# An eight-core transformer kernel: loads, weight pieces and a broadcast step of layer 0 put in another order

## The chip, the cores and the metric

One Trainium2 chip, all 8 NeuronCores, one launch. Each core runs the same program on its own copy of the inputs and nothing passes between cores. TensorE (PE in the profile) does the matrix products into PSUM, VectorE (DVE), ScalarE (ACT) and GpSimd (POOL) do the elementwise work, and SyncE (SP) issues the DMAs. The metric is the time in microseconds on the device of the slowest of the 8 cores.

## The reference, cut to what matters

Two layers over T = 2048 tokens of D = 256 numbers, in float32. Both read a layer norm of their input, and both add attention and a feed-forward part to it.

```python
xn = _layernorm(x)
# layer 0: linear attention over 16 heads, and a gated feed-forward part of 1024 hidden units
qp, kp = elu(xn @ q_w.T + q_b) + 1, elu(xn @ k_w.T + k_b) + 1
kv = einsum('bhsd,bhse->bhde', kp, v)
z  = einsum('bhsd,bhd->bhs', qp, kp.sum(tokens))
attn = einsum('bhsd,bhde->bhse', qp, kv) / (z + 1e-6)
h = silu(xn @ w_gate) * (xn @ w_up)
h_sparse = h with the two largest |h| of each group of four kept
x = x + attn @ o_w.T + o_b + h_sparse @ w_down
xn = _layernorm(x)
# layer 1: causal softmax attention, 16 heads of 128; 16 experts, the best 4 of the best 2 groups, and a shared one
x = x + softmax(q k / sqrt(128) + mask) v @ Wo + bo + experts(xn) + shared(xn)
```

## The kernel before

**Precision.** Every float32 operand of a large product is held as two parts, a high part (fp32r, rounded by ScalarE) and a low part (what is left, subtracted by VectorE or GpSimd), and a product is three matmuls, high·high, high·low and low·high (PARTS). So each operand needs a pass on ScalarE (`..._hi`) and one on VectorE or GpSimd (`..._lo`) before TensorE can read it.

**Layer 0** (`layer0`) is computed in full on every core, in four chunks of 512 tokens (n = 0 to 3). The order on each engine is written out by hand; engines are tied by semaphores only.

- *Front.* For each chunk: `statistics`, `root` (Sqrt on ScalarE), `scale`, `norm` give the normed rows; `turn(n)` transposes them (L297); `input_hi/lo` split them; `queries(n)` (L310) and `keys(n)` (L322) are projected; `query_parts`, `query_exp`, `query_features` and `key_bias`, `key_exp`, `key_features` make elu + 1; `key_token_sum(n)` adds up products of keys and tokens. Weights come as pieces of the array w0 through three staging slots, PIECES[k]: SP's `w_load(k)`, `weights_hi(k)` on ScalarE, `weights_lo(k)` on GpSimd (the first on VectorE). Piece 1 is the key and value weights together, 1024 columns. Chunks 2 and 3 of x come as one load and share their `statistics` and `root`.
- *Stage 0.* `gate_up(0, 0..7)` (L366, 12 matmuls each) make the hidden units of chunk 0, two PSUM banks each. Among them stand the sums of the attention: `key_sum`, `values`, `denominators`, `outer_weights`. `zr` is the reciprocal of the denominators of all four chunks (VectorE, 128x512), split by ScalarE and GpSimd. `spread(n)` (L452, 4 matmuls) broadcasts the reciprocals of chunk n over the head's columns into two banks, and `divide(n)` (L891) multiplies the queries by them. All four spreads stand in stage 0.
- *Chunk loop.* For n = 1 to 3 TensorE does `gate_up(n, 0..2)`, `project(n-1)`, `gate_up(n, 3)`, `down(n-1, 1)` (L386), `gate_up(n, 4..7)`, `second_turn(n-1)` (L460), `down(n, 0)`, `second_queries(n-1)`. VectorE's steps: `member` (the product gate * up, L853), `compare` (L858), `count`, `keep` (the two-of-four choice), `kept_lo` (L886), `second_sums` (L901: adds the sums in PSUM to acc, then statistics), `second_scale`, `divided_lo`.
- *Banks.* The list `uses` gives each gate_up, spread, turn, query and key step one of three pairs of banks in turn, (6, 4, 2). `bank_free` makes TensorE wait for the reader of the step three places earlier in this list: for a gate_up that is its `member`, for a spread its `divide`.
- *Tail.* After chunk 3: `project(3)`, `key_fold(k, s)` for k = 0 to 3 (L485: the keys' weights of 4 heads, folded with own queries), `down(3, 1)`, `second_turn(3)`, `second_queries(3)`, then `first_scores`. Key weights come by `wk_load(k)`, through two staging places, then `key_weights_hi(k)` (L641) and `key_weights_lo(k)` (GpSimd). `own_rows(n)` copies the core's own rows of chunk n (four DMAs) after `second_sums(n)`. `key_hi/lo(h)` empty the banks of the key folds.

**Layer 1** (`attention_and_outputs`) begins with its own block, after every engine has left layer 0. Each core takes 256 rows, in 17 steps of scores, softmax, transposes and values, then weights and experts. It is the larger part of the time and is changed only at its start: `scores(0, c)` writes four banks in turn and adds a mask (`czb`, `idb`) made from the loaded table `causal`.

## Time and profile before

| | |
|---|---|
| time, median of 3 runs | 626.48 us (625.02 to 627.02) |
| the profiled execution: its time, its span | 626.43 us, 624.7 us on core 4 (other cores 614.4 to 624.0) |
| TensorE busy | 561.3 us, 90% |
| VectorE busy | 381.8 us, 61% |
| ScalarE busy | 292.6 us, 47% |
| GpSimd busy | 132.0 us, 21% |
| mean granted clock, core 4 | 0.970 |

The span runs from the first to the last instruction on the slowest core; about 1.8 us of the time lie around it. Times in rows are counted from the start of the span. The granted clock is TensorE's, as a share of 2.4 GHz: 1.00 is 2.4, 0.50 is 1.2. An engine's idle time is shown in brackets in front of the instruction that ended it, with what released it.

### The profile page before, as it was taken

The numbers are of one execution on the slowest core, as the hardware profiler recorded it, in microseconds if no ns is written. First come the engines' busy times: TensorE is split into PE (matmuls) and PEld (weight loads), VectorE is DVE, ScalarE is ACT, GpSimd is POOL, SyncE is SP. The second block draws the span as 40 slices with busy tenths as digits, with TensorE's granted clock in tenths as the row PEclk, the third lists the DMA queues.
The fourth block names the chain that finished last, engine by engine and source line by source line (L and its number), as shares of the span: only waits on it lengthen the run. The fifth ranks groups of instructions, "written<-read, shape, count | busy, mean of one in ns | idle before, by whom it ended". The sixth has DMA issues, their size and how long they took to land.

```text
span 624.7 us, 9571 instructions; the slowest of 8 cores (614.4 to 624.7 us)
## 1 busy us (share of the span) xinstructions
PE 561.3 (90%) x3686; PEld 504.3 (81%) x3686; DVE 381.8 (61%) x713; ACT 292.6 (47%) x549; POOL 132.0 (21%) x70
## 2 busy tenths in 40 slices
PE   4599969999999997568999999999999999998786
PEld 3498847888978976556999999999989999997786
DVE  3875288798688789344355455443444443448886
ACT  2577224355465274064345444533444444664552
POOL 0349520000000002036411000000000000597662
PEclk9799987999999999779899999999999999999999
DMA  8421000000010010203001000000001000547672
GB/s 196 149 84 35 2 0 1 0 6 1 0 39 2 1 38 1 71 1 105 26 18 50 2 1 1 2 1 1 1 3 35 1 1 1 181 134 197 160 192 67
DMA packets 13904, 28.20 MB, mean 45 GB/s; under 512 B 2449, under 2 KB 7202, under 8 KB 13730
## 3 DMA queue, kind: packets, MB, share of 16 engines
q1 hardware_dynamic: 13858, 27.58, 16.0%
q8 instruction: 30, 0.49, 0.3%
q14 instruction: 16, 0.13, 0.1%
...
## 4 chain that ended last, share of the span: by engine, by line
PE 40%; DVE 4%; DMA 3%; issue 3%; ACT 3%; POOL 1%; SPq 0%; DVEq 0%; ACTq 0%; POOLq 0%
PE ps L1310 16%; PE ps L1277 15%; PE ps L1298 5%; DVE qp_f L1788 3%; DMA qp_f<-in_wexp 2%; PE ps L1318 1%; DMA estg<-in_wexp 1%; ACT w0h L1494 1%; PE ps L1369 1%; POOL w0l L1596 1%; DVE qp_f L1783 1%; PE ps L1355 1%; PE ps L1391 1%; ACT qp_f L1504 0%; DMA cT<-in_causal 0%
## 5 line engine op out<-in xcount | busy, mean ns | idle before, releaser
L1603 DVE TENSOR_REDUCE mx<-ps 128x1 f32<-128x1024 f32 (+7 forms) x48 | 42.5, 910 | 107.5 <-PE ps L1277 100.3
L1596 POOL TENSOR_TENSOR w0l<-estg,w0h 128x768 fp32r<-128x768 f32 (+1 forms) x19 | 40.2, 2132 | 234.6 <-ACT w0h L1494 234.6
L1310 PE MATMUL ps<-room_r,w0h 128*128 128x256 f32 x272 | 78.2, 288 | 0.0
L1310 PE MATMUL ps<-room_r,w0l 128*128 128x256 f32 x272 | 76.9, 283 | 0.0
L1310 PE MATMUL ps<-acc_r,w0h 128*128 128x256 f32 x272 | 76.9, 283 | 0.0
L1467 ACT ACTIVATE w0h<-ps 128x512 fp32r<-128x512 f32 x68 | 37.3, 596 | 63.0 <-PE ps L1298 62.8
L1460 ACT ACTIVATE qp_f<-ps,nb 128x1024 f32<-128x1024 f32 (+7 forms) x48 | 41.1, 864 | 39.4 <-DVE nb L1613 33.5
L366 PE MATMUL ps<-xTh,w0h 128*128 128x512 f32 x128 | 52.1, 407 | 6.2 <-DVE room_f L853 6.2
L1633 DVE TENSOR_TENSOR w0l<-ps,w0h 128x512 fp32r<-128x512 f32 x68 | 43.8, 684 | 15.3 <-ACT w0h L1467 15.3
L1310 PEld LDWEIGHTS ps<-room_r,w0h 128*128 128x128 f32 x272 | 52.2, 192 | 0.0
L1310 PEld LDWEIGHTS ps<-acc_r,w0h 128*128 128x128 f32 x272 | 52.1, 191 | 0.0
L386 PE MATMUL ps<-w0h,room_r 128*128 128x256 f32 x256 | 49.2, 290 | 3.2 <-DVE room_r L886 3.2
L1310 PEld LDWEIGHTS ps<-room_r,w0l 128*128 128x128 f32 x272 | 52.0, 191 | 0.0
L1277 PE MATMUL ps<-xTh,room_r 128*128 128x512 f32 (+2 forms) x160 | 50.9, 377 | 0.0
L366 PE MATMUL ps<-xTl,w0h 128*128 128x512 f32 x128 | 50.9, 398 | 0.0
L366 PE MATMUL ps<-xTh,w0l 128*128 128x512 f32 x128 | 50.8, 397 | 0.0
L386 PEld LDWEIGHTS ps<-w0h,room_r 128*128 128x128 f32 x256 | 41.7, 197 | 3.9 <-issue 3.7
L774 POOL TENSOR_TENSOR hh_r<-hh_f,hh_r 128x1024 fp32r<-128x1024 f32 x2 | 5.6, 2780 | 168.2 <-ACT hh_r L641 168.2
L1391 PE MATMUL ps<-xoh,w0h 128*128 128x256 f32 x100 | 29.3, 293 | 10.0 <-ACT w0h L1494 7.8
L1298 PE MATMUL ps<-ident,qp_f 128*128 128x128 f32 x272 | 36.5, 277 | 0.7 <-DVE w0l L1633 0.6
L386 PE MATMUL ps<-w0l,room_r 128*128 128x256 f32 x128 | 36.9, 288 | 0.0
L1298 PEld LDWEIGHTS ps<-ident,qp_f 128*128 128x128 f32 x272 | 31.9, 142 | 4.5 <-issue 1.3
...
## 6 DMA issues: line engine op xcount, KB each, us to landing
...
room_f<-in_w SPq DMA_DIRECT2D x7, 512.0 KB, 3.8
estg<-in_wv SPq DMA_DIRECT2D x4, 512.0 KB, 6.4
estg<-in_wo SPq DMA_DIRECT2D x4, 512.0 KB, 5.4
...
ksum_f<-in_wk SPq DMA_DIRECT2D x2, 512.0 KB, 4.8
```

Source lines behind the costliest of these rows:

```text
L366: e = nc.tensor.matmul(ps[:, pair("gate", n, i) + g, :], w[a][:, o:o + P], x[b][:, k, cols(n)], start=c == 0, stop=c == 5)
L386: e = nc.tensor.matmul(ps[:, t // 2, (t % 2) * D:(t % 2 + 1) * D], hs[a][:, j, t * P:(t + 1) * P], w[b][:, o:o + D], start=s == 0 and t % ...
L1277: e = nc.tensor.matmul(flat(a, a + w), place(qk[x], j, g)[:, k, :], xT[y][:, k, tok:tok + w], start=n == 0, stop=n == 5 and not ends, skip ...
L1298: e = nc.tensor.transpose(ps[:, turned(c), k * P:(k + 1) * P], pr[i % 2][:, t * P:(t + 1) * P], ident[:])
L1310: e = nc.tensor.matmul(ps[:, 6 + u % 2, 0:D], pt[a][:, t, :], xn[b][:, t - at, :], start=t == at and k == 0, stop=t == at + j and k == 2)
L1391: e = nc.tensor.matmul(ps[:, bank(u), z * OWN:(z + 1) * OWN], ring[a][u % RING][:, c + k * P:c + (k + 1) * P], xo[b][:, k, :], start=i == ...
L1460: nc.scalar.activation(pr[i % 2][:, a:b], flat(a, b), ACT.Exp, bias=nb[:, i % 2, k:k + 1], scale=SCALE, accum_out=rs[:, i, x:x + 1]).then_ ...
L1467: nc.scalar.activation(pth[:, c * TC:(c + 1) * TC, :], ps[:, turned(c), :].rearrange("p (t x) -> p t x", x=P), ACT.Copy).then_inc(pt_hi, 1)
L1596: nc.gpsimd.tensor_tensor(b, staged(k), a.bitcast(F32), ALU.subtract).then_inc(w_lo, 1)
L1603: nc.vector.tensor_reduce(mx[:, i % 2, x:x + 1], flat(a, b), AX.X, ALU.max).then_inc(mx_rdy, 1)
L1633: nc.vector.tensor_tensor(ptl[:, c * TC:(c + 1) * TC, :], ps[:, turned(c), :].rearrange("p (t x) -> p t x", x=P), pth[:, c * TC:(c + 1) * ...
L1788: nc.vector.tensor_tensor(h, h, cst[:, u % CSLOTS, :], ALU.mult).then_inc(hc_rdy, 1)
```

## The change

The diff is long; these are its parts.

1. *x.* Chunk 1 of x is loaded before the biases and before weight piece 1, and chunks 2 and 3 in two loads, with statistics, root and scale of their own; chunk 3's `root` stands behind `weights_hi(2)`. The key and value weights are two pieces of 512 columns (ten pieces in all), their bias two loads. VectorE makes the low parts of pieces 0 and 1, GpSimd those of 2 to 9. `magnitude(0, 0)` waits for all ten low parts (before: five).
2. *Spread.* `spread(0)` stands after `gate_up(0, 7)`, and for n of 1 to 3 `spread(n)` after `gate_up(n, 4)`, with its `divide(n)` after `member(n, 5)`; in `uses` it now stands between gates 4 and 5 of its chunk. In stage 0 the reciprocal moves behind `member(0, 6)`, and its low part from GpSimd to VectorE. `compare(1)` and `count(1)` surround `divide(0)`.
3. *Key weights.* `wk_load(2)` is issued before `own_rows(3)`, once `key_fold(0)` is done. `key_weights_hi(0)` stands inside chunk 3, the low part of piece 1 goes to VectorE. `down(3, 1)` stands before `key_fold(1, 0)`, and `root(3)` on ScalarE after four `key_hi` instead of six.
4. *Tables.* `causal` is loaded in layer 0, into the place of the bias `bo`, and `czb` and `idb` are made in the tail. Two one-element activations into `spare` bring in ScalarE's Sqrt and Exp tables.
5. *Scores.* `first_scores` makes both banks of the first half and the mask, after `second_turn(3)`; `scores(0, c)` in layer 1 begins at c = 2.

```diff
...
-            if n == 0 and i in (5, 6):
-                uses.append(("spread", i - 5, 0))
-        if n == 0:
-            uses += [("spread", 2, 0), ("spread", 3, 0)]
-        else:
+            if i == (4 if n else 7):
+                uses.append(("spread", n, 0))
+        if n:
...
                 sp.dma_start(ident[:], d["ident"]).then_inc(id_in, 16)
                 w_load(0)
+                x_load(TC, 2 * TC, 2)
                 sp.dma_start(bqc[:], d["bq0"]).then_inc(b_in, 16)
                 w_load(1)
-                sp.dma_start(bkv[:], d["bkv0"].partition_broadcast(P)).then_inc(b_in, 16)
-                x_load(TC, 2 * TC, 2)
-                x_load(2 * TC, NT, 3)
+                sp.dma_start(bkv[:, 0:D], d["bkv0"][0:D].partition_broadcast(P)).then_inc(b_in, 16)
+                x_load(2 * TC, 3 * TC, 3)
+                x_load(3 * TC, NT, 4)
                 w_load(2)
+                sp.dma_start(bkv[:, D:2 * D], d["bkv0"][D:2 * D].partition_broadcast(P)).then_inc(c_in, 16)
+                w_load(3)
...
+                sp.wait_ge(bo_add, NCH)
+                sp.dma_start(causal, d["causal"]).then_inc(causal_in, 16)
...
                 wk_load(0)
+                sp.wait_ge(qk_ps, HW)
+                wk_load(2)
                 own_rows(L)
-                for k in (2, 3):
-                    sp.wait_ge(qk_ps, (k - 1) * HW)
-                    wk_load(k)
+                sp.wait_ge(qk_ps, 2 * HW)
+                wk_load(3)
...
+                gate_up(0, 6)
+                gate_up(0, 7)
                 spread(0)
-                gate_up(0, 6)
-                spread(1)
-                gate_up(0, 7)
-                spread(2)
-                spread(3)
                 down(0, 0)
...
-                    for i in range(4, NI0):
+                    gate_up(n, 4)
+                    spread(n)
+                    for i in range(5, NI0):
...
                 key_fold(0, 0)
                 key_fold(0, 1)
+                down(L, 1)
                 key_fold(1, 0)
-                down(L, 1)
                 key_fold(1, 1)
                 key_fold(2, 0)
                 key_fold(2, 1)
                 second_turn(L)
+                pe.wait_ge(o_add, NCH)
+                pe.wait_ge(qk_lo, NH // 2)
+                pe.wait_ge(m["c_bf"], 2)
+                first_scores(nc, m)
                 second_queries(L)
                 key_fold(L, 0)
                 key_fold(L, 1)
-                pe.wait_ge(o_add, NCH)
-                pe.wait_ge(qk_lo, NH // 2)
-                first_scores(nc, m)
...
-                root(2 * TC, NT, 2)
+                root(2 * TC, 3 * TC, 2)
                 query_exp(0)
+                key_exp(0)
                 weights_hi(2)
-                key_exp(0)
+                root(3 * TC, NT, 3)
...
                 magnitude(0, 2)
+                magnitude(0, 3)
                 act.wait_ge(z_ps, 2)
                 nc.scalar.activation(zr[:], ps[:, 1, :], ACT.Identity, bias=eps[:, 0:1]).then_inc(z_eps, 1)
-                magnitude(0, 3)
                 act.wait_ge(mo_ps, 1)
                 nc.scalar.activation(moh.rearrange("p k o -> p (k o)"), ps[:, 0, :], ACT.Copy).then_inc(mo_hi, 1)
-                act.wait_ge(z_rdy, 1)
-                nc.scalar.activation(zrh, zr[:], ACT.Copy).then_inc(zr_hi, 1)
                 silu(0, 4)
                 silu(0, 5)
                 kept_hi(0, 0)
                 magnitude(0, 4)
                 silu(0, 6)
                 magnitude(0, 5)
+                magnitude(0, 6)
+                act.wait_ge(z_rdy, 1)
+                nc.scalar.activation(zrh, zr[:], ACT.Copy).then_inc(zr_hi, 1)
+                silu(0, 7)
+                magnitude(0, 7)
                 divided_hi(0)
-                silu(0, 7)
-                magnitude(0, 6)
...
-                    divided_hi(n)
                     kept_hi(n, 0)
                     silu(n, 4)
-                    root((n - 1) * TC, n * TC, n + 2)
+                    root((n - 1) * TC, n * TC, n + 3)
                     silu(n, 5)
                     second_normed(n - 1)
                     magnitude(n, 4)
                     silu(n, 6)
+                    divided_hi(n)
                     magnitude(n, 5)
+                    if n == L:
+                        key_weights_hi(0)
                     silu(n, 7)
                     magnitude(n, 6)
                     turned_hi(n - 1)
                     magnitude(n, 7)
-                key_weights_hi(0)
                 query_hi(L - 1)
                 key_weights_hi(1)
                 kept_hi(L, 1)
-                for h in range(6):
+                act.wait_ge(causal_in, 16)
+                nc.scalar.activation(czb[:], causal, ACT.Copy).then_inc(m["c_bf"], 1)
+                nc.scalar.activation(idb[:], ident[:], ACT.Copy).then_inc(m["c_bf"], 1)
+                nc.scalar.activation(spare[:], eps[:], ACT.Sqrt)
+                for h in range(4):
                     key_hi(h)
                 key_weights_hi(2)
-                root(L * TC, NT, NCH + 2)
-                key_hi(6)
-                key_hi(7)
+                root(L * TC, NT, NCH + 3)
+                key_hi(4)
+                key_hi(5)
                 second_normed(L)
-                for h in range(8, 12):
+                nc.scalar.activation(spare[:], eps[:], ACT.Exp)
+                for h in range(6, 12):
                     key_hi(h)
                 turned_hi(L)
                 key_weights_hi(3)
...
-                pool.wait_ge(zr_hi, 1)
-                nc.gpsimd.tensor_tensor(zrl, zr[:], zrh.bitcast(F32), ALU.subtract).then_inc(zr_lo, 1)
                 pool.wait_ge(wq_hi, 1)
                 nc.gpsimd.tensor_tensor(wq[1], wqst, wq[0].bitcast(F32), ALU.subtract).then_inc(wq_lo, 1)
-                for k in range(NCH):
-                    key_weights_lo(k)
+                key_weights_lo(0)
+                pool.wait_ge(wk_lo, 2)
+                key_weights_lo(2)
+                key_weights_lo(3)
...
+                def weights_lo(k):
+                    a, b = PIECES[k]
+                    dve.wait_ge(w_hi, k + 1)
+                    nc.vector.tensor_tensor(wl[:, a:b], stg[k % STG][:, 0:b - a], wh[:, a:b].bitcast(F32), ALU.subtract).then_inc(w_lo, 1)
...
-                dve.wait_ge(w_hi, 1)
-                nc.vector.tensor_tensor(wl[:, OFF_Q:OFF_KV], stg[0][:, 0:OFF_KV], wh[:, OFF_Q:OFF_KV].bitcast(F32), ALU.subtract).then_inc(w_lo, 1)
+                weights_lo(0)
                 input_lo(0)
                 dve.wait_ge(x_in[2], 16)
                 statistics(TC, 2 * TC, 1)
+                scale(TC, 2 * TC, 1)
+                norm(1)
+                dve.wait_ge(w_lo, 1)
+                weights_lo(1)
                 dve.wait_ge(b_in, 32)
                 nc.vector.tensor_scalar(nbq[:], bqc[:], -1.0, None, ALU.mult).then_inc(bq_rdy, 1)
                 nc.vector.tensor_scalar(bq1[:], bqc[:], 1.0, None, ALU.add).then_inc(bq_rdy, 1)
+                dve.wait_ge(x_in[3], 16)
+                statistics(2 * TC, 3 * TC, 2)
+                input_lo(1)
+                scale(2 * TC, 3 * TC, 2)
                 dve.wait_ge(bq_rdy, 2)
-                scale(TC, 2 * TC, 1)
-                norm(1)
-                dve.wait_ge(x_in[3], 16)
-                statistics(2 * TC, NT, 2)
-                input_lo(1)
-                scale(2 * TC, NT, 2)
                 query_features(0)
                 key_bias(0)
                 norm(2)
+                dve.wait_ge(x_in[4], 16)
+                statistics(3 * TC, NT, 3)
                 key_features(0)
+                scale(3 * TC, NT, 3)
...
-                dve.wait_ge(z_eps, 1)
-                nc.vector.reciprocal(zr[:], zr[:]).then_inc(z_rdy, 1)
                 compare(0)
+                member(0, 4)
+                count(0)
+                keep(0)
+                member(0, 5)
                 dve.wait_ge(mo_hi, 1)
                 nc.vector.tensor_tensor(mol.rearrange("p k o -> p (k o)"), ps[:, 0, :], moh.rearrange("p k o -> p (k o)").bitcast(F32),
                                         ALU.subtract).then_inc(mo_lo, 1)
-                count(0)
-                member(0, 4)
-                keep(0)
-                member(0, 5)
-                divide(0)
                 kept_lo(0)
                 member(0, 6)
-                divide(1)
+                dve.wait_ge(z_eps, 1)
+                nc.vector.reciprocal(zr[:], zr[:]).then_inc(z_rdy, 1)
                 member(0, 7)
-                divide(2)
-                divide(3)
+                dve.wait_ge(zr_hi, 1)
+                nc.vector.tensor_tensor(zrl, zr[:], zrh.bitcast(F32), ALU.subtract).then_inc(zr_lo, 1)
+                compare(1)
+                divide(0)
+                count(1)
                 divided_lo(0)
                 for n in range(1, NCH):
...
-                    compare(g)
-                    count(g)
                     if n >= 2:
+                        compare(g)
+                        count(g)
...
+                    divide(n)
+                    member(n, 6)
                     divided_lo(n)
-                    member(n, 6)
...
-                for h in range(6):
+                dve.wait_ge(wk_hi, 2)
+                dve.wait_ge(wk_lo, 1)
+                nc.vector.tensor_tensor(wkl[1], wkr[1], wkh[1].bitcast(F32), ALU.subtract).then_inc(wk_lo, 1)
+                for h in range(4):
                     key_lo(h)
                 second_sums(L)
-                key_lo(6)
-                key_lo(7)
+                key_lo(4)
+                key_lo(5)
                 second_scale(L)
-                for h in range(8, 12):
+                for h in range(6, 12):
                     key_lo(h)
...
-    n = 0
-    for k in range(KT):
-        for a, b in PARTS:
-            qk, x = (m["qkh"], m["qkl"])[a], (m["xTh"], m["xTl"])[b]
-            nc.tensor.matmul(m["ps"][:, 0, :], qk[0][:, k, NT // 2 - 1, :], x[:, k, 0:CH], start=n == 0, stop=n == KT * len(PARTS) - 1)
-            n += 1
+    j = NT // 2 - 1
+    for c in range(2):
+        n = 0
+        for k in range(KT):
+            for a, b in PARTS:
+                qk, x = (m["qkh"], m["qkl"])[a], (m["xTh"], m["xTl"])[b]
+                e = nc.tensor.matmul(m["ps"][:, c, :], qk[0][:, k, j, :], x[:, k, c * CH:(c + 1) * CH], start=n == 0,
+                                     stop=n == KT * len(PARTS) - 1 and c == 0, skip_group_check=True)
+                n += 1
+    e = nc.tensor.matmul(m["ps"][:, 1, CH - P:CH], m["idb"][:], m["czb"][:], start=False, stop=True, skip_group_check=True)
+    e.then_inc(m["s_ps"], 1)
...
```

On SyncE at the start of the program, before and then after: `acc_f` is x, `room_f` the staging of weights, `bkv` the key and value bias.

```order
L241 DMA acc_f<-in_x 128x512 x2
L259 DMA ident<-in_ident 128x128
L247 DMA room_f<-in_w 128x512
L261 DMA bqc<-in_bq 128x2
L247 DMA room_f<-in_w 128x1024
L263 DMA bkv<-in_bkv 128x512
L241 DMA acc_f<-in_x 128x1024
L241 DMA acc_f<-in_x 128x2048
L247 DMA room_f<-in_w 128x1024
```

```order
L246 DMA acc_f<-in_x 128x512 x2
L264 DMA ident<-in_ident 128x128
L252 DMA room_f<-in_w 128x512
L246 DMA acc_f<-in_x 128x1024
L267 DMA bqc<-in_bq 128x2
L252 DMA room_f<-in_w 128x512
L269 DMA bkv<-in_bkv 128x256
L246 DMA acc_f<-in_x 128x1024 x2
L252 DMA room_f<-in_w 128x512
L273 DMA bkv<-in_bkv 128x256
```

Chunk 1 (the first 128x1024 of x) now stands ahead of the bias `bqc` and weight piece 1, and what follows is cut in halves.

On VectorE in the chunk loop, chunk 1, from `member(1, 4)` (L853, in the changed kernel L877) behind `second_sums(0)` on, before and then after:

```order
L853 TENSOR_TENSOR room_f<-sg_f,ps 128x512 [waits a_hs_hi,a_hs_lo,a_gu_ps,a_sg_rdy]
L886 TENSOR_TENSOR room_r<-hh_f,room_r 128x512 [waits a_hs_hi] x4
L813 RECIPROCAL rstd<-rstd 128x4 [waits a_sqrt_rdy]
L908 SCALAR_TENSOR_TENSOR nb<-mv,rstd 128x4 [waits a_rstd_rdy]
L853 TENSOR_TENSOR room_f<-sg_f,ps 128x512 [waits a_gu_ps,a_sg_rdy]
L895 TENSOR_TENSOR qp_r<-qp_f,ath 128x2x512 [waits a_at_hi]
L853 TENSOR_TENSOR room_f<-sg_f,ps 128x512 [waits a_gu_ps,a_sg_rdy] x2
L913 TENSOR_TENSOR xTl<-ps,xTh 128x512 [waits a_t2_hi] x2
```

```order
L877 TENSOR_TENSOR room_f<-sg_f,ps 128x512 [waits a_hs_hi,a_hs_lo,a_gu_ps,a_sg_rdy]
L910 TENSOR_TENSOR room_r<-hh_f,room_r 128x512 [waits a_hs_hi] x4
L837 RECIPROCAL rstd<-rstd 128x4 [waits a_sqrt_rdy]
L932 SCALAR_TENSOR_TENSOR nb<-mv,rstd 128x4 [waits a_rstd_rdy]
L877 TENSOR_TENSOR room_f<-sg_f,ps 128x512 [waits a_gu_ps,a_sg_rdy]
L915 TENSOR_TENSOR qp_f<-qp_f,ps 128x2x512 [waits a_zb_ps]
L877 TENSOR_TENSOR room_f<-sg_f,ps 128x512 [waits a_gu_ps,a_sg_rdy]
L919 TENSOR_TENSOR qp_r<-qp_f,ath 128x2x512 [waits a_at_hi]
L877 TENSOR_TENSOR room_f<-sg_f,ps 128x512 [waits a_gu_ps,a_sg_rdy]
L937 TENSOR_TENSOR xTl<-ps,xTh 128x512 [waits a_t2_hi] x2
```

`divide(n)` (L915) stands between two `member` rows (L877), ahead of `divided_lo` (L919), which itself has one `member` more ahead of it.

On SyncE in the tail, before and then after: `resid` rows are `own_rows`, `hh_f` and `ksum_f` the two places of the key weights.

```order
L255 DMA hh_f<-in_wk 128x1024 [waits a_hs_lo,a_hs_hi]
L252 DMA resid<-acc_f 16x256 [waits a_o_add]
L252 DMA resid<-acc_f 16x256 x3
L255 DMA hh_f<-in_wk 128x1024 [waits a_qk_ps]
L255 DMA ksum_f<-in_wk 128x1024 [waits a_qk_ps]
```

```order
L260 DMA hh_f<-in_wk 128x1024 [waits a_hs_lo,a_hs_hi]
L260 DMA hh_f<-in_wk 128x1024 [waits a_qk_ps]
L257 DMA resid<-acc_f 16x256 [waits a_o_add]
L257 DMA resid<-acc_f 16x256 x3
L260 DMA ksum_f<-in_wk 128x1024 [waits a_qk_ps]
```

The third load of key weights has moved ahead of the own rows of chunk 3.

## Rows read from the trace of the kernel before

**Rows 1.** TensorE, 17 to 60 us: start us, us, engine, line, operation, tiles, [idle before <-releaser].

```profile
...
29.20 0.50 PE L310 MATMUL ps<-xTh,w0h 128*128 128x512 f32 x1 [2.45 <-DVE qp_f L837]
...
39.08 0.58 PE L310 MATMUL ps<-xTh,w0h 128*128 128x512 f32 x1
...
```

**Rows 2.** VectorE and ScalarE, 7 to 30 us, in order of time.

```profile
...
8.03 1.38 DVE L818 TENSOR_SCALAR room_f<-acc_f,mv,rstd 128x256 f32<-128x256 f32 x4
...
18.11 3.40 DVE L818 TENSOR_SCALAR room_f<-acc_f,mv,rstd 128x256 f32<-128x256 f32 x4
...
25.27 1.28 ACT L579 ACT_TABLE_LOAD   x1
...
26.57 1.06 ACT L579 ACTIVATE qp_f<-qp_f 128x1024 f32<-128x1024 f32 x1
...
```

**Rows 3.** DMA issues by line, 0 to 30 us: count, KB, us to landing.

```profile
...
acc_f<-in_x SPq DMA_DIRECT2D x1, 512.0 KB, 11.5
...
```

**Rows 4.** VectorE, GpSimd and TensorE, 81 to 111 us.

```profile
...
81.10 3.35 DVE L981 RECIPROCAL bkv<-bkv 128x512 f32<-128x512 f32 x1 [1.90 <-ACT bkv L694]
...
84.37 5.58 DVE L858 TENSOR_TENSOR room_f<-room_f 128x1536 bf16<-128x1536 f32 x3
...
85.19 2.00 POOL L792 TENSOR_TENSOR w0l<-bkv,w0h 128x512 fp32r<-128x512 f32 x1 [14.40 <-ACT w0h L699]
...
93.97 0.77 PE L366 MATMUL ps<-xTh,w0h 128*128 128x512 f32 x1 [5.36 <-DVE room_f L853]
...
100.93 1.22 DVE L891 TENSOR_TENSOR qp_f<-qp_f,ps 128x1024 f32<-128x1024 f32 x1
...
110.75 0.40 PE L366 MATMUL ps<-xTh,w0h 128*128 128x512 f32 x1
...
```

**Rows 5.** Busy time by stretch, L366 alone, then L386 alone: PE, PEld, PEclk, DMA.

```profile
...
110.75:118.94 8.19, 8.19 (x36) 6.58 (x36) 1.00 0.00 0
...
94.00:100.00 6.00, 5.43 (x12) 3.74 (x12) 0.50 0.00 0
...
124.56:130.31 5.75, 5.75 (x48) 5.70 (x47) 1.00 0.02 4
...
```

**Rows 6.** VectorE and TensorE, 126 to 143 us.

```profile
...
126.27 3.50 DVE L858 TENSOR_TENSOR room_f<-room_f 128x1536 bf16<-128x1536 f32 x3 [0.76 <-ACT room_f L603]
...
134.90 1.21 DVE L901 TENSOR_TENSOR acc_f<-acc_f,ps 128x1024 f32<-128x1024 f32 x1
...
138.18 0.69 DVE L853 TENSOR_TENSOR room_f<-sg_f,ps 128x512 f32<-128x512 f32 x1
...
138.78 2.49 DVE L886 TENSOR_TENSOR room_r<-hh_f,room_r 128x512 fp32r<-128x512 f32 x4
...
138.92 0.50 PE L366 MATMUL ps<-xTh,w0h 128*128 128x512 f32 x1 [0.27 <-DVE room_f L853]
...
142.34 0.73 PE L460 MATMUL ps<-ident,acc_f 128*128 128x128 f32 x2 [0.41 <-ACT acc_f L622]
...
```

**Rows 7.** All engines, 228 to 287 us.

```profile
...
232.01 5.69 DVE L858 TENSOR_TENSOR room_f<-room_f 128x1536 bf16<-128x1536 f32 x3
...
248.99 0.36 PE L386 MATMUL ps<-w0h,room_r 128*128 128x256 f32 x1 [3.20 <-DVE room_r L886]
...
257.75 2.39 SPq L252 DMA_DIRECT2D resid<-acc_f  x4
...
265.09 1.06 ACT L641 ACTIVATE hh_r<-hh_f 128x1024 fp32r<-128x1024 f32 x1 [15.06 <-DMA hh_f<-in_wk]
...
268.67 0.55 PE L485 MATMUL ps<-qp_r,hh_r 128*128 128x256 f32 x1 [10.77 <-issue]
...
286.45 0.47 PE L1277 MATMUL ps<-xTh,w0h 128*128 128x512 f32 x1 [0.45 <-PEq L237]
...
```

**Rows 8.** GpSimd and TensorE at the start of layer 1.

```profile
...
294.28 1.22 POOL L1581 CAST xol<-xTl 128x512 fp32r<-128x512 f32 x1
...
296.67 0.25 PE L1329 MATMUL ps<-wgh,xoh 128*128 128x16 f32 x1 [0.65 <-DVE wgl L1734]
...
```

77 lines of the change are left out of this document (38 added, 39 removed).

## Prediction, made before the changed kernel was run

> **What bounds the kernel now.** I took the views in this order: the page for the balance of engines, the chain of waits, TensorE's rows with the idle time ahead of each, then the rows of the engine that each idle stretch names, and the busy time by stretch for the granted clock. TensorE is busy 90% of the span, so only its waits, and the half clock that follows them, can be won or lost. Layer 1, from 286.45 us on [rows 7], is untouched beyond its first steps; I take it to follow its start unchanged. In layer 0 TensorE waits in four places. At the front, queries of chunk 1 start at 29.20 for VectorE's features, and from there TensorE runs without a gap, queries of chunk 2 starting at 39.08 [rows 1]. In stage 0 it waits 5.36 us for `member(0, 4)`, and the granted clock is 0.50, that is 1.2 GHz, in the 6 us after it starts again at 93.97 [rows 4, 5]. In each chunk it waits under 1 us, 0.27 and 0.41 in the first of them [rows 6]. In the tail it waits 3.20 us for `kept_lo` and 10.77 us for key weights that are converted only at 265.09 [rows 7].
>
> All prices are these rows' own. A gate_up is a third of the 36 matmuls in 8.19 us, 2.73 us, so a matmul of 512 columns takes 0.2275 us and a spread of four 0.91 us; a down is 5.75 us [rows 5]. With the first matmul's latency I use 2.75 and 0.95.
>
> **Front.** Chunk 1 lands 11.5 us after its issue at about 4 us [rows 3], hence at 15.5; it now has 832 KB ahead of it instead of 1,600 KB. Read in proportion it lands near 9 us. Even 3 us later it would not count, since VectorE is busy with chunk 0 until 12.15. From there: statistics and root 2.4, then `norm(1)`. Its four rows took 3.40 us with GpSimd at work and 1.38 without [rows 2]; GpSimd has nothing now, so it ends at 16.0, as TensorE ends queries(0). Piece 1 follows at 16.7, keys(0) run 17.05 to 19.95. ScalarE then needs relu 1.25, input parts 1.1, root 0.2, the Exp table 1.28 and exp 1.06 [rows 2], from 17.0 to 21.9, and VectorE 1.4: queries(1) start at 23.3 instead of 29.20. Part is given back: `root(3)` puts a Sqrt load and another Exp load, 1.28 us each, ahead of query_exp(1). ScalarE's order is key_exp(0) to 26.7, weights_hi 27.2, load and root 28.7, relu 29.95, input parts 30.95, load 32.2, exp 33.3, then features to 34.7. TensorE would be ready at 33.3 (35.0 if its clock falls after the 3.3 us idle), so queries(2) start at 34.8 instead of 39.08 [rows 1]: **−4.3 us**. Bounds: 0 (chunk 1 no earlier) and −5.9 (nothing given back). GpSimd now has two more pieces to do before its third key sum; I get 62.9 for the end of it where TensorE wants it at 63.4, so this costs nothing, with 2 us as the other end.
>
> The Trainium skill (ScalarE: Activation LUTs, What ACT_TABLE_LOAD costs) puts a switch of tables at 1.28 us for the load and about 1.38 us for a drain, 2.66 us in all. Here the next activation follows the load of 25.27 at 26.57, so 1.30 us is all that the rows show [rows 2]. By the Trainium skill queries(2) would start 2.8 us later.
>
> **Stage 0.** Shifted by −4.3, gate_up(0, 4) starts at 76.7 and magnitude 3 is ready at 75.5. `compare(0)` took 5.58 us with GpSimd busy for 2.00 of them, and 3.50 where GpSimd was idle [rows 4, 6]; GpSimd is idle now, so it ends at 79.05. `member(0, 4)` ends at 80.2, ahead of gate_up(0, 7)'s need, so the 5.36 us wait is gone and gates 6 and 7 run to 87.8. But the wait moves: spread(0) needs the low part of the reciprocal, and on VectorE stand ahead of it count and keep 5.1 (134.90 − 126.27 − 3.50 [rows 6]), member and mol 1.3, kept_lo 2.4, member 0.65, reciprocal 3.35 [rows 4], ScalarE's copy and silu(7) 1.25, member 0.65, the low part 0.65: 80.2 + 15.35 = 95.6. TensorE idles 7.8 us. It then has 0.95 + 5.75 of work; as before about 6 us of it run at 1.2 GHz, worth 3 us: gate_up(1, 0) starts at 105.3 instead of 110.75 [rows 4]. That is −5.4 in all, **−1.1 us** from this stage although three spreads (2.85 us) and three divides (1.22 each [rows 4]) left it.
>
> **Chunk loop.** spread(n) costs 0.95 where it stands. More comes from its place. VectorE is busy without a gap from 126.27 to 138.18, where `member(1, 4)` starts, and TensorE's gate_up(1, 7) waits for it [rows 6]. With the spread in the ring of banks it is gate_up(n, 6) that waits for `member(n, 4)`, and gate_up(n, 7) for `divide(n)`. Counted in times of before, gates 4, spread, 5 end at 136.8; gate 6 starts at 138.95 and ends 141.9; VectorE goes on with kept_lo 2.49, scale 0.3, member 0.65, divide 1.22 to 143.3; gate 7 runs 143.35 to 146.3, and second_turn ends at 147.1 instead of 144.25 (it started at 142.34 [rows 6]). **+2.85 us a chunk**, 8.55 for three. Bounds: 0.95 if VectorE keeps up, and 2.85 plus a fall of the clock.
>
> **Tail.** Chunk 3 is entered at −5.4 + 2 × 2.85 = +0.3. In times of before: second_turn(2) to 231.2, down, queries, projection, key_fold(0) to 245.5. `compare(7)` starts at 234.2, not 232.01, since ScalarE has a key copy (1.06) more in chunk 3, but takes 3.5, not 5.69 [rows 7], for GpSimd does one key piece early and VectorE the other. kept_lo ends at 246.8; down(3, 1) runs 246.85 to 252.6; o_add at 253.9. The third key weights are issued at 245.5, land after 4.8 at 250.3, and are split by 253.8, so the 10.77 us wait [rows 7] is gone; key folds run to 259.3 with 0.95 us waited. Then second_turn(3) needs heads 6 and 7, which ScalarE reads after second_normed(3) (258.3 to 260.4, behind own rows that take 2.39 to issue [rows 7] and 1.9 to land) and the Exp load: 263.2, a new wait of 3.85. Turn 0.95, first_scores 2.9, second_queries 2.75, features 1.85, two key folds 2.9, and 1.7 for a stretch at 1.2 GHz after that wait: 276.3; layer 1 starts 2.05 later, at 278.4 instead of 286.45. **−8.05 us** (chunk 3's 2.85 is in it). Ends: −10.9 with no lost clock and no wait for the turn, −4 if each of the three waits costs 1.3 more.
>
> **Start of layer 1.** The scores done early are hidden; what bounds it is GpSimd: its copies of the own rows end at 295.5, 9.2 us after its start, and the logits began at 296.67 [rows 8], 10.4 after. They can now start at 9.45: **−0.95 us**. Its Exp load was hidden before.
>
> **Sum.** −5.4 + 5.7 − 8.05 − 0.95 = −8.7 on 626.43 us of the profiled execution, 0.05 below the median of the runs: 617.7 us.
>
> **Rivals.**
> (a) Forecast: 617.7, range of its own 614.5 to 621. Chance 0.52.
> (b) VectorE isn't late in the chunks; a spread costs 0.95: 617.7 − 3 × 1.9 = 612.0. Against it stands VectorE's gapless 11.9 us. 0.12.
> (c) The tail's wait only moves: own rows, then second_normed(3), then the turn, 4 us worse: 621.7. 0.16.
> (d) **Slower.** The two new idles of a chunk, 2.1 and 1.5 us with one gate between, make the clock fall; stage 0's 5.36 did [rows 4, 5]; after the front's 2.45 us the work up to 39.08 took 9.88 us, which is queries 2.75, turn 0.95, keys 2.9 and token sums 3.3 at full speed [rows 1]. A pair of idles lies between. Each fall costs 3 us or more; at 3.9 a chunk the sum is 629.4. It decides from 2.9 a chunk. 0.08.
> (e) Chunk 1 lands no earlier, since the first loads are limited together: 622.0. 0.08.
> (f) A table load holds ScalarE for as long again as its row: the two loads of the front and those of the tail that stand on the path take 1.3 us more each, some 4 in all: 621.7. The 1.30 us from load to exp speaks against it [rows 2]. 0.04. (It is the drain that the Trainium skill, ScalarE: Activation LUTs, What ACT_TABLE_LOAD costs, adds to each load.)
>
> (a) has a little of its tail, and (c), (e) and (f) have their whole weight, below 624.6, 0.3% under before. 0.3% is what a measurement of this kernel can tell from no change. Faster 0.85, same 0.06, slower 0.09. The range 611.5 to 623.5 leaves out (d) and some of the ends.
>
> **What would show it.** PE's first L321 of chunk 1 near 23.3 and of chunk 2 near 34.8; in ScalarE two more table loads ahead of 35 us; a wait of 7 to 8 us ahead of the first L463; waits ahead of gates 6 and 7 of each chunk, the second released by L915; the first L496 of key_fold(2) without its 10.77 us, a wait of about 4 ahead of L471 in the tail; logits 9.4 us after layer 1's start. The forecast is wrong if spread(0) waits under 4 us or over 11, if the chunks' waits are absent, or if granted clock 0.50 shows in the chunk loop.

## The result, and the profile after

The changed kernel takes 623.66 us, the kernel before 626.92 us beside it (medians). In some executions of any of these kernels a group of cores shows a lower granted clock and the time is some per cent longer; such times, and the rows of such cores, are left out of every comparison below, and where a single time was left, there is no ratio. The times left are 622.90 to 624.79 us, the ratio 0.9948 with a 95% interval of 0.9932 to 0.9964. On a second chip the ratio was 0.9935 (0.9906 to 0.9965). So the change gains 3.3 us, where 8.7 were forecast, and the time lies just above the range given.

The spans of two cores of the changed kernel, and their mean granted clock:

```profile
core 1: 622.8 us, clock 0.973
...
core 4: 618.1 us, clock 0.977
```

Core 4, on which the forecast was worked out, went from 624.7 to 618.1 us. The kernel's time is now core 1's, and core 1 went from 621.2 to 622.8. The mean of the eight spans fell by 2.8, from 620.6 to 617.8 us.

**Front, core 4.** TensorE, start, duration, what it did, idle time ahead. They answer to [rows 1].

```profile
23.18 0.50 PE L321 MATMUL ps<-xTh,w0h 128*128 128x512 f32 x1 [2.48 <-DVE qp_f L861]
...
34.64 0.57 PE L321 MATMUL ps<-xTh,w0h 128*128 128x512 f32 x1
...
58.93 3.72 PE L342 MATMUL ps<-room_f 128*128 128x256 f32 x16 [2.11 <-DVE room_f L865]
```

The first two are forecast to 0.2 us (23.3 and 34.8), although the granted clock fell to 0.57 behind the wait of 2.48 us (23 to 27 us). The third is new: token sum 3 waits 2.11 us for VectorE's key features. The cause stands two engines back, in ScalarE's and GpSimd's rows of the same core:

```profile
54.27 1.06 ACT L597 ACTIVATE room_f<-room_f 128x1024 f32<-128x1024 f32 x1 [3.65 <-POOL ksum_f L784]
...
41.45 2.37 POOL L784 TENSOR_TENSOR ksum_f<-room_f 128x1024 f32<-128x1024 f32 x1
...
46.12 2.42 POOL L789 TENSOR_TENSOR acc_f<-acc_f,bo 128x1024 f32<-128x1024 f32 x1
48.48 3.39 POOL L779 TENSOR_TENSOR w0l<-room_f,w0h 128x1024 fp32r<-128x1024 f32 x1
51.83 2.35 POOL L784 TENSOR_TENSOR ksum_f<-ksum_f,room_f 128x1024 f32<-128x1024 f32 x1
```

`key_exp(3)` waits for GpSimd's second key sum (L784, at 51.83), and that sum stands behind a bias addition and one more piece. The wait is on a count that stands for a free buffer, and the kernel's own text shows that it asks for more than the buffer needs:

```python
                def key_exp(n):
                    if n >= 2:
...
                        act.wait_ge(ksum_rdy, n - 1)
...
                    nc.scalar.activation(kf[n % 2], ks[n % 2], ACT.Relu, scale=-1.0).then_inc(rk_rdy, 1)
...
                    nc.gpsimd.tensor_tensor(ksum[:], kf[0] if n == 1 else ksum[:], kf[n % 2], ALU.add).then_inc(ksum_rdy, 1)
```

The last line is GpSimd's sum. `key_exp(3)` writes `kf[1]`. The first sum (n = 1) reads `kf[1]` and was done at 43.82; the second reads `kf[0]`, yet for n = 3 the wait asks for two sums. In the kernel before, `key_exp(3)` started at 56.74, 1.2 us after that sum's end, so the count cost nothing. No run lowers it, so what that would gain is open.

**Stage 0, core 4**, TensorE, then busy time by stretch (PE, PEld, DVE, ACT, POOL, granted clock, DMA share, GB/s), for [rows 4, 5]:

```profile
97.59 0.76 PE L463 MATMUL ps<-w0h,hdb 32*128 32x512 f32 x1 [7.94 <-DVE w0l L1022]
...
99.56 0.58 PE L397 MATMUL ps<-w0h,room_r 128*128 128x256 f32 x1
...
108.00 0.40 PE L377 MATMUL ps<-xTh,w0h 128*128 128x512 f32 x1
```

```profile
98.00:104.00 6.00, 6.00 (x25) 5.15 (x25) 6.00 (x10) 1.06 (x1) 0.00 (x0) 0.50 0.00 0
104.00:110.00 6.00, 6.00 (x38) 5.67 (x38) 1.90 (x4) 0.41 (x1) 0.00 (x0) 0.88 0.01 3
```

The wait of 7.94 us is the 7.8 of the forecast, 2 us later. Spread and down then take 10.4 us, 3.7 more than the 6.7 of full speed, at a granted clock of 0.50, the 1.2 GHz level.

**Chunk 1**, for [rows 6], and **tail**, for [rows 7], core 4, TensorE:

```profile
136.18 0.50 PE L377 MATMUL ps<-xTh,w0h 128*128 128x512 f32 x1 [1.66 <-DVE room_f L877]
140.60 0.50 PE L377 MATMUL ps<-xTh,w0h 128*128 128x512 f32 x1 [1.41 <-DVE qp_f L915]
```

```profile
249.28 0.36 PE L397 MATMUL ps<-w0h,room_r 128*128 128x256 f32 x1 [0.89 <-DVE room_r L910]
...
260.69 0.39 PE L496 MATMUL ps<-qp_r,hh_r 128*128 128x256 f32 x1 [1.10 <-DVE w0l L947]
266.40 1.97 PE L471 MATMUL ps<-ident,acc_f 128*128 128x128 f32 x8 [4.03 <-DVE w0l L947]
...
281.08 0.47 PE L1312 MATMUL ps<-xTh,room_r 128*128 128x512 f32 x1 [1.83 <-PEq L242]
```

The two waits of a chunk are there, and the granted clock stays 1.00 through them. The 10.77 us for key weights are gone, the turn waits 4.03, and layer 1 starts at 281.08 instead of 286.45.

**Start of layer 1**: the logits of core 4, then of core 1 with what ScalarE waits for, and the load of the router's table on each. They answer to [rows 8].

```profile
289.99 0.38 PE L1361 MATMUL ps<-wgh,xoh 128*128 128x16 f32 x1 [2.54 <-POOL xol L1610]
```

```profile
294.48 0.35 PE L1361 MATMUL ps<-wgh,xoh 128*128 128x16 f32 x1 [6.08 <-DVE wgl L1763]
...
292.62 0.23 ACT L1549 ACTIVATE wgh<-wg 128x32 fp32r<-128x32 f32 x1 [4.85 <-DMA tie<-in_tie]
```

```profile
tie<-in_tie SPq DMA_DIRECT2D x1, 128.0 KB, 8.4
```

```profile
tie<-in_tie SPq DMA_DIRECT2D x1, 128.0 KB, 4.5
```

The 8.4 us is core 1's, 4.5 core 4's; it is 7.7 to 8.4 on cores 1, 3, 5 and 7, and on cores 1, 3 and 7 TensorE waits 6.1 us. And the clock falls after either wait, in this stretch of core 4:

```profile
291.00:297.00 6.00, 6.00 (x26) 5.42 (x26) 2.08 (x7) 1.19 (x2) 5.92 (x5) 0.53 0.05 20
```

The twelve small matmuls of the logits take 2.73 us where they took 1.48 before (1.7 on cores 0, 2 and 6, where the clock fell later), and attention, from the logits to the last turn of probabilities, 225.4 us (median of the cores) instead of 222.9. Counted from the start of layer 1 to that turn it is 235.4 us instead of 232.9 on the mean of the cores.

### The profile page after: what moved, and what is told of

It reads as the page before. It is cut to its first block, busy times and chain, and to the rows that moved or that the text cites. A ratio compares the mean times of both kernels' runs of the same rounds, so it can differ in the third digit from the quotient of the medians.

```text
span 622.8 us, 9586 instructions; the slowest of 8 cores (612.4 to 622.8 us)
## 1 busy us (share of the span) xinstructions
PE 561.7 (90%) x3686; PEld 505.0 (81%) x3686; DVE 378.1 (61%) x718; ACT 296.9 (48%) x555; POOL 124.9 (20%) x68
## 4 chain that ended last, share of the span: by engine, by line
PE 41%; DMA 5%; DVE 4%; issue 2%; ACT 2%; SPq 0%; DVEq 0%; ACTq 0%
PE ps L1342 16%; PE ps L1312 15%; PE ps L1330 5%; DVE qp_f L1817 2%; DMA estg<-in_wexp 2%; DMA qp_f<-in_wexp 2%; PE ps L1387 2%; PE ps L1401 2%; DMA tie<-in_tie 1%; PE ps L1350 1%; DVE qp_f L1812 1%; ACT w0h L1526 0%; PE ps L1361 0%; ACT room_r L1542 0%; ACT qp_f L1536 0%
## 5 line engine op out<-in xcount | busy, mean ns | idle before, releaser
L377 PEld LDWEIGHTS ps<-xTh,w0h 128*128 128x128 f32 x128 | 24.1, 188 | 17.2 <-DVE room_f L877 6.2
```

Source lines behind the costliest of these rows:

```text
L377: e = nc.tensor.matmul(ps[:, pair("gate", n, i) + g, :], w[a][:, o:o + P], x[b][:, k, cols(n)], start=c == 0, stop=c == 5)
```

## The experiments

Times of events below are medians over the eight cores of one profiled execution (six for e1, four for e12), in us, worked out from TensorE's rows. Attention is counted from the logits to the last turn, the last stage from there to TensorE's last matmul. Ratios are to the kernel before on the same chip, with intervals.

```
kernel                  tok.sum3  down(0,1)  turn(2)  turn(3)  layer 1  logits  attention  last stage  ratio
before                    61.1      124.0     225.9    272.7    285.1   294.9    222.9       99.4
changed                   58.2      120.8     232.1    265.6    281.1   291.4    225.4       98.1      0.9948 (0.9932 to 0.9964)
e12 changed, again        59.1      121.4     232.7    266.4    282.2   291.3    224.0      102.1      0.9935 (0.9906 to 0.9965)
e1 spreads back           58.7      121.8     223.7    261.6    277.0   286.8    225.5       99.6      0.9889 (0.9842 to 0.9936)
e2 GpSimd order           56.6      118.8     230.2    263.4    279.2   289.8    225.5       98.5      0.9909 (0.9875 to 0.9942)
e3 router semaphore       58.3      120.6     231.9    265.2    280.9   289.8    225.5      103.9      0.9948 (0.9923 to 0.9974)
e13 e3, again             58.5      120.9     232.2    265.5    281.4   290.3    224.0      101.2      0.9918 (0.9882 to 0.9953)
e4 e1 + e2 + e3           56.3      118.5     220.4    258.9    274.6   283.5    225.6      101.4      0.9812 (0.9762 to 0.9862)
e14 e3 + logits later     58.4      121.2     232.4    265.9    281.7   290.8    220.1       99.5      0.9853 (0.9801 to 0.9904)
e9 tail order             58.3      121.2     232.5    261.6    275.5   284.5    225.3      100.6      none
e10 e4 + logits + tail    56.6      118.9     220.8    255.3    269.1   278.4    220.1      100.4      0.9660 (0.9637 to 0.9682)
e11 e10 + stage 0         56.8      117.5     219.4    253.3    267.1   276.2    220.1      102.3      0.9635 (0.9613 to 0.9656)
```

**Spreads back in stage 0.** The core of the edit:

```
-                gate_up(0, 6)
-                gate_up(0, 7)
                 spread(0)
+                gate_up(0, 6)
+                spread(1)
+                gate_up(0, 7)
+                spread(2)
+                spread(3)
                 down(0, 0)
...
-                    spread(n)
```

> All four spreads and all four divides are back in stage 0, and the reciprocal ahead of the comparisons, all in the order of the kernel before; front, key weights, tail and first scores stay as changed. Theory (the move of the spreads costs 2.8 us a chunk and brought stage 0 nothing: from token sum 3 to gate_up(1, 0) it lasted 49.35 us before and 49.1 us after): 8.4 us less in the chunks, 0.3 more in stage 0, so about 615.5 us, with waits under 0.5 us ahead of gates 6 and 7 of a chunk and a wait of about 5 us for member(0, 4). Rival 1 (the waits of the chunks come from the new order of ScalarE's and VectorE's work around them, and a spread costs only its 0.95 us): about 621. Rival 2 (the time is set by the late small loads at the start of layer 1, which wait for the slowest of eight cores loading together): under 3 us gained.

Up to the last chunk the theory held: chunks take 42 us again instead of 44.8, stage 0 is 0.5 longer, and second_turn(2) comes 8.4 us earlier. But layer 1 starts only 4.0 earlier. The rest is given back in the tail, where TensorE now waits longer for VectorE (core 0, TensorE, then its clock by stretch):

```profile
243.12 0.36 PE L399 MATMUL ps<-w0h,room_r 128*128 128x256 f32 x1 [2.92 <-DVE room_r L915]
```

```profile
243.00:249.00 6.00, 5.88 (x36) 5.91 (x37) 3.51 (x5) 3.04 (x6) 2.38 (x1) 0.72 0.04 16
```

In the changed kernel this wait was 0.89 and the clock behind it 1.00: the waits of chunk 3 had given VectorE the time that it needs here. On core 0 the wait is 2.0 us longer, the down behind it 1.5, and second_turn(2), which waits for ScalarE again, 1.1. So moving the spreads costs 4.0 us net (3.8 with the two cores that are left out), and not the 8.4 that its rows show one by one. Of the expected 8.1 us the time gained about 3.7 (0.9948 to 0.9889, the intervals just overlap). The figure of rival 1, 621 us, came out, but not its mechanism: the waits of the chunks did go with the spreads.

**GpSimd's order.**

```
                 weights_lo(5)
-                output_bias(0)
                 weights_lo(6)
                 key_sums(2)
                 weights_lo(7)
-                output_bias(1)
                 weights_lo(8)
                 key_sums(3)
                 weights_lo(9)
+                output_bias(0)
+                output_bias(1)
```

> The changed kernel with GpSimd's two additions of the output bias for chunks 0 and 1 moved behind its third key sum, nothing else. Theory (key_exp(3) waited 3.65 us for GpSimd's second key sum, which stood behind one more piece and a bias addition): key_exp(3) starts 1.4 us earlier, TensorE's wait of 2.2 us for key_features(3) falls to about 0.8, all of stage 0 moves by it, and its half clock stays: 1.4 us less, 622.3 us. Rival (VectorE's features come late because of ScalarE's and VectorE's own order, or the time is taken back at the 7.9 us wait of stage 0): no change, 623.7.

ScalarE's wait on core 4 falls from 3.65 to 2.23 us, and TensorE has none ahead of token sum 3:

```profile
53.38 1.06 ACT L597 ACTIVATE room_f<-room_f 128x1024 f32<-128x1024 f32 x1 [2.23 <-POOL ksum_f L784]
```

Token sum 3 starts 1.6 us earlier, down(0, 1) 2.0, layer 1 1.9. The theory held for these starts, at 1.9 us instead of 1.4; the ratio is lower than the changed kernel's by 2.4 us of time, with overlapping intervals.

**The router weights' semaphore.**

```
-sp.dma_start(wg[:], d["wg"]).then_inc(b_in, 16)
+sp.dma_start(wg[:], d["wg"]).then_inc(wg_in, 16)
...
-                        act.wait_ge(b_in, 64)
+                        act.wait_ge(wg_in, 16)
```

> The changed kernel with the 16 KB of router weights on a semaphore of their own, so that ScalarE's copy of them no longer waits for the 128 KB table that is loaded last of the small loads; nothing else. Theory (on four of eight cores that table lands 7.7 to 8.4 us after its issue and holds the logits 6.1 us, on the other four they wait 2.5 us for GpSimd's copies): on the late cores the logits start 2.5 to 3.6 us earlier, at GpSimd's copies like on the others, so spans of the late cores fall by about 3 us, the mean span by 1.6, and the slowest core's time by 2 to 3: about 621.3 us. Rival (the table's late landing shows other loads that are late, the value weights above all, and these hold layer 1 next): under 0.5 us.

The logits of the late cores do come earlier: on core 1 at 289.76, with this wait:

```profile
289.76 0.28 PE L1361 MATMUL ps<-wgh,xoh 128*128 128x16 f32 x1 [2.54 <-POOL xol L1612]
```

The time does not follow. The last stage took 103.9 us instead of 98.1, and its weight loads of 384 KB 6.3 us instead of 5.0. I took this for loads that hold one another, now that the cores arrive closer together, and tested it below. The rival's own figure, under 0.5 us of gain, is what the ratio shows.

**Three together.** The three edits above in one kernel.

> The three edits of the runs before this one in one kernel: spreads and divides back in stage 0, bias additions behind the third key sum, router weights on their own semaphore. If the three causes are separate, the gains add: 8.1 + 1.4 + 2.4 = 11.9 us, so about 611.8 us. If the time gained in front is taken back at the wait for member(0, 4) in stage 0, 613.3; if late loads of layer 1 hold the end, about 614 or more.

Layer 1 starts 6.5 us earlier than in the changed kernel (4.0 + 1.9, and 0.6 more), the logits 7.9. The time gains 8.5 us (0.9948 to 0.9812), the last stage is 3.3 longer. The median of 616.7 us is nearest to the last case.

**The logits later.** This kernel has the semaphore of the router weights too.

```
                     if i + 1 < N:
                         scores(i + 1, 0)
                         scores(i + 1, 1)
-                    if i == 0:
-                        logits()
                     turn(i, 0)
                     turn(i, 1)
...
                         scores(i + 1, 2)
+                    if i == 0:
+                        logits()
                     turn(i, 2)
```

> The changed kernel with the router weights on their own semaphore (as in the run with that alone) and the logits moved behind the first two turns and scores(1, 2), into a free half bank, where GpSimd's copies and the weights are long there. Theory (what the first scores won was lost to the wait for the logits and to the clock after it: 12 matmuls of 2.73 us where they took 1.48 before, granted clock 0.53 in 291 to 297 us, and attention 225.0 us long on the mean instead of 223.2): no wait over 1 us at the logits, no half clock there, attention from first scores to last turn 4 us shorter; if the end follows, 619.5 us. Rival (the eight cores then reach the expert weights still closer together, and their loads take it back, as with the semaphore alone, where 384 KB took 6.3 us instead of 5.0 and the last stage 103.6 us instead of 98.3): no faster than 623, although the last turn of attention comes 4 us earlier.

The wait shrinks to 0.50 us and the half clock goes (core 0):

```profile
289.98 0.28 PE L1361 MATMUL ps<-wgh,xoh 128*128 128x16 f32 x1 [0.50 <-POOL xol L1612]
```

```profile
291.00:297.00 6.00, 6.00 (x47) 5.55 (x47) 4.44 (x8) 2.44 (x5) 5.92 (x5) 1.00 0.02 6
```

47 matmuls stand where 31 stood on this core of the changed kernel at a clock of 0.72, and 26 on core 4 at 0.53. Only one time was left, 619.11 us, so it ran again:

> The logits moved later, with that semaphore, once more, for an interval: attention 220.1 us instead of 225.0, and 4 us faster than the changed kernel if the last stage is 100.2 us again, 6 if it is 98.3.

0.9853 against 0.9935 for the changed kernel on the same chip: 5.1 us, for the semaphore and the later logits together; these intervals do not overlap. Against the semaphore alone (e13, 0.9918) it is 4.1 us, with intervals that just overlap. The column of attention overstates the edit, since two turns and a score now stand ahead of the logits. From the start of layer 1 to the last turn it took 229.2 us here, 232.9 in e13, 234.4 in e3 and 235.0 in the changed kernel the first time (medians): 3.7 to 5.2 us for the later logits. The theory held; the last stage did not take it back.

**All four together.**

> All four edits together: spreads in stage 0, bias additions behind the third key sum, router weights on their own semaphore, logits later. Sum of what each did to the start of layer 1 and to attention: 3.8 + 1.9 + 1.6 + 2.5 = 9.8 us ahead of the changed kernel at the last turn. If the end follows: 614. If the loads of the last stage take back 3 to 5 us, because the cores are in step: 617 to 619.

Only one time, 613.66 us; last turn 11.6 us earlier than in the changed kernel, last stage about 4 longer. Too few times for a verdict.

**Do loads hold the last stage?** Two kernels leave out the loads of the later mixing tables, with and without the semaphore, so a part of their output is not computed:

```
                     if u + 2 * STAGED < NI1:
                         weights_in(2 * NW + u + 2 * STAGED)
-                    if u + CSLOTS < NI1:
-                        combine_in(u + CSLOTS)
```

> The run with the router weights' semaphore, and without the loads of the mixing tables for units 4 and up (about 2.2 of 14.2 MB a core): those units use the tables of earlier ones, so this part of the output is left out. Theory (the last stage is held by the loads of eight cores together): the load of 384 KB takes 5 us again instead of 6.3, and the stage lasts 98 us or less instead of 103.6. Rival (the stage was longer for another reason, such as the clock): 103 us again.

> The changed kernel without the loads of the mixing tables for units 4 and up, as in the run before this one: this part of the output is left out. If loads hold the last stage only where cores are in step, the stage lasts 97 to 98.3 us (it was 98.3 with the tables); if loads hold it always, it falls as much as in the run before, by 3 us or more.

The last stage takes 97.1 us (four cores) and 96.8, the 384 KB loads 3.7 and 3.6 us on the mean. Core 0 of the changed kernel, then of the kernel without tables (count, KB, median us from issue to landing):

```profile
qp_f<-in_wexp SPq DMA_DIRECT2D x13, 384.0 KB, 4.8
estg<-in_wexp SPq DMA_DIRECT2D x12, 384.0 KB, 5.0
```

```profile
qp_f<-in_wexp SPq DMA_DIRECT2D x13, 384.0 KB, 4.1
estg<-in_wexp SPq DMA_DIRECT2D x12, 384.0 KB, 3.4
```

Both stages are shorter than in every execution with the tables (98.1 to 103.9), so loads hold this stage. By how much, single executions do not tell: 1.3 us against the changed kernel's first, more against the others. Whether a kernel or an execution makes it longer, two second executions had to tell:

> The changed kernel once more, on the chip of the two runs after this one, as their measure and to see how far one profiled execution differs from the next. Theory (the slowest core is set by the router's table and by the loads of the last stage): cores differ by several us at the logits, last stage 98 to 99 us on the mean, load of 384 KB about 5.0 us. If the last stage lies above 101 us here, its length is a matter of the execution and not of the kernel, and the loss seen with the semaphore alone proves nothing.

> The router weights' semaphore alone, once more. Theory (with it the cores reach the last stage closer together and their loads hold one another): last stage 101 us or more again, no faster than the changed kernel. Rival (the 103.6 us were one execution's): last stage as in the run before this one, and 1.5 to 3 us faster in time.

With the semaphore: 101.2 us this time (103.9), loads 5.5 us (6.3), ratio 0.9918 (0.9882 to 0.9953). The changed kernel: on the four cores left 100.5 to 103.9 us, against 97.1 to 99.6 on all eight the first time, although nothing in it had changed; ratio 0.9935. So the length of the last stage differs by 2.7 us between two executions of one kernel, and by 4 between these two, and the 103.9 prove nothing against the semaphore. Its own effect on the time lies within the intervals. That cores in step make it longer stays open: where the cores started their logits within 4 us of each other the stage took 100.4 to 103.9 us (six executions), where they lay 4.2 and 4.7 us apart 99.5 and 99.6, and where they lay 5.9 to 7.3 us apart 98.1 to 102.3 (six executions).

**The tail's order.**

```
-                key_hi(4)
-                key_hi(5)
+                for h in range(4, 8):
+                    key_hi(h)
                 second_normed(L)
-                nc.scalar.activation(spare[:], eps[:], ACT.Exp)
-                for h in range(6, 12):
-                    key_hi(h)
+                key_hi(8)
+                key_hi(9)
                 turned_hi(L)
+                key_hi(10)
+                key_hi(11)
+                nc.scalar.activation(spare[:], eps[:], ACT.Exp)
                 key_weights_hi(3)
```

> The changed kernel with one edit in the tail of layer 0: ScalarE copies heads 6 and 7 ahead of second_normed(3), heads 8 and 9 and the turned rows ahead of the Exp table load, and VectorE follows. Theory (the 4.03 us wait of second_turn(3) is for heads 6 and 7 behind the own rows' copies, second_normed(3) and the Exp load, and 1.7 us of half clock follow it): the turn starts 3.3 us earlier, second_queries without a wait, layer 1 starts 4.4 us earlier on every core. Rival (the end does not follow, since the small loads of layer 1 land late on half of the cores and the logits wait for them): under 1.5 us at the end.

TensorE's row on core 4:

```profile
261.38 0.70 PE L471 MATMUL ps<-ident,acc_f 128*128 128x128 f32 x3
262.25 0.77 PE L471 MATMUL ps<-ident,acc_f 128*128 128x128 f32 x5 [0.16 <-ACT acc_f L633]
```

The wait is down to 0.16 us and the clock stays 1.00 (258 to 270 us); layer 1 starts 5.6 us earlier, 1.2 more than expected. One time (620.47 us) and a last stage of 100.6 us leave its own worth in time open.

**Five and six together.** The five are spreads, GpSimd's order, semaphore, logits and tail. The sixth edit is in stage 0; its part in VectorE's order:

```
                 compare(0)
+                member(0, 4)
+                member(0, 5)
+                divide(0)
```

> The four edits together (spreads in stage 0, bias additions behind the third key sum, router weights on their own semaphore, logits later) and the tail order of the run before this one. Layer 1 starts at 275.1 - 4.4 = 270.7 us, the last turn of attention follows 220.1 us after the logits as with the four, and the end comes 4.4 us earlier than with the four, unless the loads of the last stage take it back: 609.5 us, at the other end 613.

> The five edits and a sixth in stage 0: member(0, 4), member(0, 5) and divide(0) straight behind compare(0), silu(0, 6) ahead of kept_hi(0, 0), and GpSimd's low part of the second query weights ahead of the reciprocal's. The wait of 5.37 us for member(0, 4) falls to about 1.3, others of 1.5 us come ahead of spread(2) and down(0, 0), which VectorE's chain to kept_lo(0) holds: gate_up(1, 0) 2.3 us earlier, and up to 4.5 if the clock does not fall. Rival (VectorE's work is the bound of stage 0 and chunk 1 in any order): no change from the five.

The five: 607.5 us (606.25 to 607.88), ratio 0.9660; layer 1 at 269.1, expected 270.7. The six: 606.0 us (605.31 to 606.89), 0.9635 (0.9613 to 0.9656), against 628.3 us for the kernel before on the same chip. Stage 0's wait for `member(0, 4)` falls from 5.37 to 1.01 us; down(0, 0) then waits for VectorE's `kept_lo` (core 4):

```profile
84.55 0.47 PE L379 MATMUL ps<-xTh,w0h 128*128 128x512 f32 x1 [1.01 <-DVE room_f L884]
```

```profile
96.11 0.35 PE L399 MATMUL ps<-w0h,room_r 128*128 128x256 f32 x1 [1.31 <-DVE room_r L917]
```

down(0, 0) starts 2.8 us earlier, but gate_up(1, 0) only 1.4 where 2.3 were expected, and layer 1 2.0. This is the fastest version found, ahead of both kernels; the intervals of five and six overlap, so the sixth edit's own worth in time is not shown.

## Why the prediction was wrong

- **Front: held, but for one term.** −4.3 us at queries(2) was −4.4. The step that failed: GpSimd's two more pieces before its third key sum, "so this costs nothing, with 2 us as the other end". I had looked at the third sum, whose end TensorE wants. What was late was `key_exp(3)`, whose semaphore asks for the second sum. e2 prices it at 1.9 us. The other end was the right one.
- **Stage 0: mechanism right, clock under-sized.** The wait moved to the reciprocal's low part as forecast (7.8, measured 7.94), but 3.7 us were lost at 1.2 GHz where I took 3. Entering the chunks the kernel was 2.75 us ahead on core 4, not 5.4: 2.65 us lost, some 1.9 of them from the front and 0.7 from the clock.
- **Chunks: held.** +2.85 forecast, +2.8 measured, both waits at their places, clock 1.00; rival (d) did not come.
- **Tail: held as a sum.** The forecast's 278.4 leaves out the +0.3 with which it enters chunk 3, so its start of layer 1 is 278.7; with the 2.65 us lost above and 0.25 less from the chunks that makes 281.1, and the row has 281.08. The end of −10.9 "with no lost clock and no wait for the turn" is too narrow: by the same sum 3.85 and 1.7 us less make −13.6, and e9, which took out that wait and clock, measured 5.6 us. And e1 shows what I had not priced: with the chunks shorter the tail waits longer, so the move of the spreads costs 4.0 us net.
- **Start of layer 1: failed, and by the most.** "They can now start at 9.45: −0.95 us". From the start of layer 1 to the last turn the changed kernel took 2.6 us more on the mean of the cores, and 0.2 more on core 4, not 0.95 less. On core 4 the logits start 8.91 us after layer 1, against 10.22 before (the forecast's 9.2 and 10.4 are 9.05 and 10.22 by its own rows). But scores done earlier left TensorE 2.54 us without work there, and with the half clock after it attention took 1.5 us more (224.0 to 225.5). I had named the clock in rival (d) for the chunks, and not asked here. On cores 1, 3 and 7 the copy of the router weights waited for the table loaded last, and the logits start 12.5 us after layer 1. e14 prices wait, clock and table together at 5.1 us of the kernel's time.
- **Which core.** I forecast the slowest core of one profile. It gained 6.6 us, but it had been late in that execution (1.1 us at queries(1) against the mean of the cores), and another core sets the time now. The mean of the cores gained 2.8: 4.0 up to the start of layer 1 and some 1 us in the last stage, less the 2.6 above. The last stage differs by as much between executions, so that 1 us is no effect of the change.

Of the rivals, (a)'s waits came and its time did not; (c) with 621.7 us and (e) with 622.0 were nearer in time but for other reasons: the tail's wait did not grow, and chunk 1 landed early. (f) is refuted by ScalarE's rows of the front of core 4:

```profile
30.79 1.28 ACT L590 ACT_TABLE_LOAD   x1
32.09 1.06 ACT L590 ACTIVATE qp_f<-qp_f 128x1024 f32<-128x1024 f32 x1
```

1.30 us from load to exp. The Trainium skill (ScalarE: Activation LUTs, What ACT_TABLE_LOAD costs) adds a drain of about 1.38 us to each switch. With it queries(2) would have started at 37.6 by the forecast's own sum, an estimate, and the row has 34.64: the trace does not show that drain.

One row of the forecast can now be read more closely. `compare(0)` took 5.58 us beside GpSimd's piece of 2.00 and another one behind it [rows 4], which the trace of before has as:

```profile
87.15 2.24 POOL L794 TENSOR_TENSOR xol<-room_f,xoh 128x512 fp32r<-128x512 f32 x1
```

A compare takes 3.50 us where GpSimd is idle [rows 6]. In the kernel with six edits that second piece is done earlier, and one piece is left beside it:

```profile
79.30 4.51 DVE L889 TENSOR_TENSOR room_f<-room_f 128x1536 bf16<-128x1536 f32 x3
...
80.12 2.00 POOL L818 TENSOR_TENSOR w0l<-bkv,w0h 128x512 fp32r<-128x512 f32 x1 [6.11 <-ACT w0h L715]
```

And a piece of the same size in the front of the changed kernel, core 4, while VectorE waits:

```profile
54.15 1.29 POOL L779 TENSOR_TENSOR w0l<-room_f,w0h 128x512 fp32r<-128x512 f32 x1
```

So each piece of 512 columns costs VectorE 1.0 us (5.58, 4.51, 3.50), and the piece itself takes 2.00 us instead of 1.29. The Trainium skill (SBUF — State Buffer, SBUF: two separate sides) says that of a VectorE operation with two inputs in SBUF and a GpSimd operation that reads SBUF the one that starts first blocks the other for its whole instruction. These rows agree as far as they go: both engines' operations are longer where they meet, and the loss grows by the piece. They do not show which instruction blocked which.
